# A decoder layer on eight cores: state decays in PSUM by state index, products on GpSimd, another B/C order

## The chip, the cores and the metric

One Trainium2 chip, 8 cores, one launch. Each core computes half a sequence (128 of 256 tokens) of one of four batch entries, and nothing is exchanged between cores. The metric is the device time of the slowest core in microseconds. The kernel before takes 141.55 us (median of 3 runs, 141.16 to 142.1).

## What is computed

The reference is a decoder layer in post-norm form on x (4, 256, 256) and a context (4, 256, 128):

```python
x = layernorm(x + delta_rule_attention(x))     # 16 heads of 16, recurrence over 256 steps
x = layernorm(x + ssm(context, z=x))           # state-space block, 256 channels, 16 states
x = layernorm(x + moe(x))                      # 2 shared, 16 routed experts, top 4
```

The state-space block, which the change touches, is for each channel e, state index n and step t:

```python
u     = silu(conv4(in_proj @ context))
delta = softplus(dt_proj @ dt_lo + b);   A = -exp(A_log)          # B, C, dt_lo = x_proj @ u
h[e,n,t] = exp(delta[e,t] * A[e,n]) * h[e,n,t-1] + delta[e,t] * u[e,t] * B[n,t]
y[e,t]   = sum_n h[e,n,t] * C[n,t] + D[e] * u[e,t];   y = y * silu(z)
```

Only z comes from the attention, so h can be computed beside it. All is float32.

## The kernel before, in words

Channels lie on 128 partitions in two halves (e), time on the free axis (L = 256). Every core scans the whole 256 steps (padded at the front where it owns the first half) and keeps the last OWN = 128. The 16 state indices (DS) go in NIT = 8 iterations of NS = 2. An iteration i of the stage consists of

- `decays(i)` (line 920, ScalarE): four exponentials of 128x255, one for each index and channel half, into the SBUF buffer decay[i % 2]. The first column of each stays 0 (memset in `begin`, line 1186), so one scan runs over all four stretches. It waits for scan i-2, whose buffer it takes.
- "dbu" (`state_inputs`, line 468): the product du * B of 128x1024 into the state buffer hst[i % 4], on GpSimd for the iterations of POOL_DBU (0 to 3), on VectorE for the others. From iteration 4 on it waits for the sum of iteration i-4.
- `scan(i)` (line 1121, VectorE): one TENSOR_TENSOR_SCAN of 128x1024, decay and input from SBUF, in place.
- "add" (`add_states`, line 1128, VectorE): the product of the kept 128 steps with C, 128x512, in place.
- `sum_states(i)` (line 622, TensorE): the sum over state indices in one PSUM bank, by matmuls with the identity.

At the end `y_out` (line 1134) adds D * u, and `gate_y` multiplies with silu(z).

B and C reach all partitions by way of HBM: ScalarE writes the projected rows into `rows`, SyncE sends them to scr_x (`keep_rows`, line 490), and `spread_rows(j)` (line 494) loads four quarters of four state indices each, B by line 497 and C by line 498. Quarter j serves the iterations 2j and 2j+1.

The attention runs beside this on the same engines. After a triangular solve on VectorE ("solve0" to "solve2", lines 1146 to 1180) come tile_t (ScalarE and VectorE), four quarters of products on TensorE ("UW", line 726, copied by ScalarE at line 976; "GQ", lines 740 to 751, copied by ScalarE in "top", line 960) and a recurrence of 16 chunks: ScalarE copies a state ("mv", line 988), TensorE multiplies it ("S", line 656), and so on in turn. Its end is osq, osum, ors, on, wo, ln and lnorm for the two halves j of the tokens, then z. "vt" (line 1217) transposes v on VectorE, and "vv" (line 582) copies it on GpSimd.

The order of work on each engine is not written out. `work()` (line 243) lists every piece as `op(engine, name, which, us, after, takes, frees)` with an assumed time, and `Plan.play` (line 116) places them: of the open pieces it takes the one with the least earliest start plus LATER, and among equals the one with the longest way to the end. It also assigns PSUM banks: seven of the eight are handed out (takes, frees), and one (IDLE_BANK) is for matmuls that keep TensorE busy (FILL, line 639). The engines then execute their lists in order and wait by semaphores, so a plan's assumed times have no part in the execution but through the order and the banks.

LATER (line 82) holds shifts in us of single pieces, and HOP the assumed delay between engines:

```python
k = min(open_, key=lambda k: (ways[k][0] + LATER.get(k, 0.0), -way[k]))
```

## Time and profile before

| | us |
|---|---|
| median of 3 runs | 141.55 (141.16 to 142.1) |
| profiled execution: span of its slowest core (6), which is the one shown | 133.8 |
| spans of the 8 cores in it | 127.9 to 133.8 |
| median run less the span | 7.75 |
| VectorE busy in the span | 83.8 |
| ScalarE busy | 55.0 |
| GpSimd busy | 26.3 |
| TensorE matmul busy | 102.8 |

The span goes from a core's first to its last instruction; the profile gives no other time of that execution, so what lies around the span is shown by the median of the runs. The profile shows one execution. "Busy" leaves out waiting by semaphores, but an instruction that has begun and is held up by another engine counts as busy for as long as it lasts. L468 is line 468. In a timeline a row is one instruction or several like ones merged; "[7.79 <-X]" is idle time of the engine ahead of it, and what ended it.

### The profile page before, as it was taken

How to read it: one execution, taken by the hardware profiler on the slowest of the kernel's cores; microseconds unless marked ns; L12 is line 12 of the kernel's file. 1: busy time of each engine (PE TensorE's matmuls, PEld its weight loads, DVE VectorE, ACT ScalarE, POOL GpSimd, SP SyncE). 2: the span in 40 equal slices, each digit the busy share in tenths (PEclk: the TensorE clock that was granted, in tenths of full speed). 3: DMA queues.
4: the chain of work that ended last, by engine and by line, in shares of the span. 5: the costliest groups of instructions: out<-in, count | busy, mean ns of one | idle time of the engine just before them, and what ended most of it. 6: DMA issues, size and time to landing. Idle time of an engine off the chain costs nothing.

```text
span 133.8 us, 2960 instructions; the slowest of 8 cores (127.9 to 133.8 us)
## 1 busy us (share of the span) xinstructions
PE 102.8 (77%) x1206; PEld 72.0 (54%) x1208; DVE 83.8 (63%) x145; ACT 55.0 (41%) x126; POOL 26.3 (20%) x23
## 2 busy tenths in 40 slices
PE   6599507999950499973199987679987999999950
PEld 2176207974420496641197755547634566889820
DVE  2010893289999501999999989978481987640031
ACT  3055731269900869250797687350131000505000
POOL 0000192000098209996000000000202000000001
PEclk9999975799998569999555599955999999999996
DMA  2999993000969990000000000397998000000001
GB/s 58 229 278 299 320 349 138 0 2 15 124 66 173 283 294 8 0 5 0 0 5 0 5 0 5 129 285 179 290 287 280 25 5 0 2 0 0 0 0 39
DMA packets 9095, 13.97 MB, mean 104 GB/s; under 512 B 689, under 2 KB 7035, under 8 KB 8955
## 3 DMA queue, kind: packets, MB, share of 16 engines
q1 hardware_dynamic: 9083, 13.79, 38.1%
q8 instruction: 9, 0.15, 0.5%
q14 instruction: 3, 0.02, 0.1%
HBM read 13.63 MB, written 0.16 MB: 103 GB/s over the span
## 4 chain that ended last, share of the span: by engine, by line
PE 31%; DVE 16%; DMA 11%; issue 7%; SPq 4%; ACT 3%; POOL 3%; POOLq 0%; DVEq 0%; ACTq 0%
DMA bc_b<-scr_x 9%; PE bank L841 8%; DVE hst_all L1126 8%; PE bank L819 5%; PE bank L629 4%; SPq L498 3%; PE bank L656 3%; PE bank L830 2%; POOL hst_all L468 2%; PE bank L783 2%; PE bank L740 1%; PE bank L726 1%; PE bank L639 1%; PE bank L744 1%; DMA scr_x<-rows 1%
## 5 line engine op out<-in xcount | busy, mean ns | idle before, releaser
L1126 DVE TENSOR_TENSOR_SCAN hst_all<-decay,hst_all 128x1024 f32<-128x1024 f32 x8 | 22.5, 2808 | 7.9 <-POOL hst_all L468 7.8
L639 PE MATMUL bank<-zeros 128*128 128x512 bf16 x68 | 17.8, 411 | 1.3 <-DVE zeros L1317 1.2
L930 ACT ACTIVATE decay<-delta,neg_a 128x255 f32<-128x255 f32 x32 | 13.6, 503 | 10.2 <-DVE hst_all L1126 10.0
L656 PE MATMUL bank<-mv,steps 64*32 64x16 f32 x496 | 8.0, 193 | 7.9 <-ACT mv L988 6.7
L554 POOL TENSOR_SCALAR ln_r<-ln_mv 128x1 f32<-128x1 f32 (+1 forms) x3 | 0.7, 233 | 66.1 <-DVEq L1089 34.5
L656 PEld LDWEIGHTS bank<-mv,steps 64*32 64x32 f32 x496 | 6.6, 122 | 11.7 <-ACT mv L988 8.0
L468 POOL TENSOR_TENSOR hst_all<-du,bc_b 128x1024 f32<-128x1024 f32 x4 | 11.7, 2960 | 5.6 <-DMA bc_b<-scr_x 5.6
L639 PEld LDWEIGHTS bank<-zeros 128*128 128x128 bf16 x70 | 7.1, 104 | 9.8 <-issue 2.4
L726 PE MATMUL bank<-vkp,tile_t 64*64 64x48 f32 x128 | 6.7, 289 | 6.5 <-DVE tile_t L1229 6.5
L629 PE MATMUL bank<-hst_all,const 128*128 128x256 f32 x32 | 11.2, 485 | 0.5 <-DVE hst_all L1132 0.5
L841 PE MATMUL bank<-w,hst_all 128*128 128x256 f32 (+1 forms) x50 | 11.2, 381 | 0.0
L819 PE MATMUL bank<-w,v_silu 128*128 128x352 f32 x36 | 11.1, 463 | 0.0
L710 PE MATMUL bank<-ekq,steps 64*64 64x48 f32 x128 | 5.9, 273 | 5.7 <-POOL steps L542 5.7
L726 PEld LDWEIGHTS bank<-vkp,tile_t 64*64 64x64 f32 x128 | 6.5, 207 | 7.1 <-ACT tile_t L971 7.0
L841 PEld LDWEIGHTS bank<-w,hst_all 128*128 128x128 f32 (+1 forms) x50 | 9.3, 190 | 1.3
L710 PEld LDWEIGHTS bank<-ekq,steps 64*64 64x64 f32 x128 | 5.8, 192 | 6.1 <-issue 6.1
L1043 ACT ACTIVATE hst_all<-bank 128x512 f32<-128x512 f32 (+1 forms) x7 | 3.9, 552 | 12.5 <-PE bank L830 11.9
L629 PEld LDWEIGHTS bank<-hst_all,const 128*128 128x128 f32 x32 | 7.4, 242 | 2.2 <-DVE hst_all L1132 0.6
L819 PEld LDWEIGHTS bank<-w,v_silu 128*128 128x128 f32 x36 | 6.7, 190 | 3.4
L1132 DVE TENSOR_TENSOR hst_all<-hst_all,bc_c 128x512 f32<-128x512 f32 x8 | 7.3, 927 | 0.6
L542 POOL TENSOR_SCALAR steps<-ekq,const 128x512 f32<-128x512 f32 x3 | 4.7, 1581 | 15.3 <-DVE ekq L1205 15.3
L1349 DVE SCALAR_TENSOR_TENSOR tt<-tt,bank 128x256 f32<-128x256 f32 x1 | 0.4, 420 | 10.0 <-PE bank L846 10.0
(144 smaller groups left out, 162.5 us busy)
## 6 DMA issues: line engine op xcount, KB each, us to landing
w<-in_w SPq DMA_DIRECT2D x3, 1056.0 KB, 13.4
bc_b<-scr_x SPq DMA_DIRECT2D x4, 512.0 KB, 10.8
w<-in_w SPq DMA_DIRECT2D x1, 1664.0 KB, 16.3
early<-in_b SPq DMA_DIRECT2D x1, 1584.0 KB, 9.8
w<-in_w SPq DMA_DIRECT2D x1, 1536.0 KB, 20.1
bc_c<-scr_x SPq DMA_DIRECT2D x4, 256.0 KB, 11.6
early<-in_xk SPq DMA_DIRECT2D x1, 528.0 KB, 5.9
late<-in_late SPq DMA_DIRECT2D x1, 528.0 KB, 8.8
```

Of the source, the lines that this page charges most:

```text
L468: return engine.tensor_tensor(h, du[:, :, :].unsqueeze(1).broadcast_to([P, NS, 2, L]), bc_b[:, NS * i:NS * i + NS, :].unsqueeze(2).broadca ...
L542: pool.tensor_scalar(tile_k[:, :, g, :], ekq[:, :, C:2 * C], head_swap[:, g:g + 1], None, ALU.mult).then_inc(s_tile_kp, 1)
L629: mm = pe.matmul(o[:, 0:2 * OWN].rearrange("p (e t) -> p e t", e=2), ident, hst[i % NH][:, n, :, L - OWN:L], start=(i == 0 and n == 0), st ...
L639: pe.matmul(bank[IDLE_BANK][:, 0:IDLE_N], zeros[:, 0:P], zeros[:, :], start=True, stop=True)
L656: mm = pe.matmul(out_at(half, odd, slice(to, to + TP)), steps[r, odd, place(half, c), kind, :, :].rearrange("p g n -> p (g n)"), mv[r, 2 * ...
L710: mm = pe.matmul(o[r, W3 * j:W3 * j + W3], tile_k[r, m, :, :].rearrange("p g n -> p (g n)"), ekq[r, m, :], start=True, stop=True, skip_gro ...
L726: mm = pe.matmul(slots(o, half)[r, :, c, :], tile_t[r, m, :, :].rearrange("p g n -> p (g n)"), vkp[r, m, 0:3 * C], start=True, stop=True, ...
L819: mm = pe.matmul(o[:, 0:FB], x3T[:, kt, :], w1[:, kt, FB * j:FB * j + FB], start=(kt == 0), stop=(kt == KT - 1))
L841: pe.matmul(o[:, 0:D], hT[r, f, :], w2[r, f, :], start=(f == 0), stop=False)
L930: act.activation(decay[i % 2][:, n, e, 1:L], delta[:, e, 1:L], ACT.Exp, scale=neg_a[:, e, NS * i + n:NS * i + n + 1]).then_inc(s_decay, 1)
L1126: dve.tensor_tensor_scan(h, flat(decay[i % 2][:, :, :, :]), h, 0.0, ALU.mult, ALU.add).then_inc(s_scan, 1)
L1132: dve.tensor_tensor(h, h, bc_c[:, NS * i:NS * i + NS, :].unsqueeze(2).broadcast_to([P, NS, 2, OWN]), ALU.mult).then_inc(s_hc, 1)
```

## The change

- The decays go to PSUM. Two banks, D0 and D1, are taken, and each holds one state index (two stretches of 256). `decays` now writes one index half per plan entry, 32 of them, and waits for the scan of two indices before.
- The scan is split by index: 16 scans of 128x512 that read the decay from PSUM and the input from SBUF. The last two free the banks.
- A new piece "zcol" sets the two first columns of each bank to 0 by two memsets on VectorE. The memsets of `begin` and their semaphore are gone.
- POOL_DBU is range(1, 8): GpSimd computes the products of iterations 1 to 7, VectorE that of iteration 0.
- The plan's assumed times and waits for B/C, the decays, scans, adds and sums, HOP and all of LATER are other ones. So the orders of all engines and the banks can differ anywhere.

```diff
@@ -74,21 +74,19 @@
 
 
 
-HOP = 0.15
+HOP = 0.1
 BLOCK, FETCH = 128, 3.75
 W_ENGINE = "act"
 LOADS = dict(xk=5.4, wq=.9, const=.5, ctx=.9, wv=1.0, rest=1.0, late=2.5)
-POOL_DBU = range(0, 4)
+POOL_DBU = range(1, NIT)
 LATER = {
-    ("act", "decay", 1): 1, ("act", "decay", 7): 12.3, ("act", "dt", 0): -7, ("act", "kn", 0): 3.5, ("act", "mv12", 0): 12,
-    ("act", "mv3", 0): -20.3, ("act", "mv6", 0): -1.5, ("act", "mv8", 0): -17.2, ("act", "ors0", 0): 0.6,
-    ("act", "osq0", 0): -0.3, ("act", "q", 0): 1.9, ("act", "tables", 0): 8, ("act", "tile_t", 0): -0.6,
-    ("act", "top1", 0): 1.6, ("act", "top2", 0): 0.3, ("dve", "add", 3): -0.6, ("dve", "add", 4): -1.5,
-    ("dve", "add", 6): 15.5, ("dve", "dbu", 7): 8, ("dve", "osum0", 0): -2.5, ("dve", "scan", 6): 5.5,
-    ("dve", "tile_t", 0): 2.5, ("pe", "GQ3", 0): 0.6, ("pe", "O0", 0): 0.3, ("pe", "S2", 0): 0.3, ("pe", "UW3", 0): 0.3,
-    ("pe", "beta", 0): 0.9, ("pe", "out", 3): 8, ("pe", "sum", 1): 0.4, ("pe", "sum", 2): 1.5, ("pe", "sum", 4): 37.8,
-    ("pe", "sum", 5): 241, ("pe", "turn", 0): 0.9, ("pe", "wo0", 0): 17.4, ("pe", "wo1", 0): 38.8, ("pe", "xe", 0): 3.8,
-    ("pool", "dbu", 2): 8, ("pool", "dbu", 3): 8, ("sp", "bc", 0): 4.8,
+    ("act", "P0", 0): 4.2, ("act", "UW3", 0): 0.7, ("act", "decay", 2): 1.1, ("act", "decay", 16): 0.3, ("act", "decay", 23): -7.4,
+    ("act", "decay", 30): 24.7, ("act", "mv10", 0): -14.7, ("act", "mv2", 0): -38.9, ("act", "mv5", 0): -66.7, ("act", "ors0", 0): 0.5,
+    ("act", "top1", 0): 1.8, ("act", "u", 0): 5.0, ("dve", "add", 0): 2.9, ("dve", "gated", 1): 20.4, ("dve", "lnorm", 0): 25.3,
+    ("dve", "osum1", 0): -5.8, ("dve", "scan", 7): 3.2, ("dve", "vt", 0): -3.0, ("dve", "zcol", 0): -0.9, ("pe", "GQ2", 0): 0.2,
+    ("pe", "O0", 1): 1.6, ("pe", "S1", 0): -23.1, ("pe", "S13", 0): -22.8, ("pe", "S6", 0): 1.7, ("pe", "S9", 0): -2.4,
+    ("pe", "UW2", 0): 0.3, ("pe", "UW3", 0): 1.4, ("pe", "hid", 8): -27.2, ("pe", "out", 2): 1.1, ("pe", "ssk", 0): -32.5,
+    ("pe", "sum", 4): 12.4, ("pe", "sum", 6): 27.6, ("pe", "xe", 0): -54.0, ("sp", "bc", 1): 23.6,
 }
 
 
@@ -255,7 +253,7 @@
     dtlo = op("act", "rows", 0, 1.1, [rows], frees=["xdbl"])
     neg_a = op("act", "neg_a", 0, .5, [tables])
     kept = op("sp", "rows", 0, .3, [dtlo], lag=3.3)
-    bcs = [op("sp", "bc", j, .9, [kept], lag=4.5) for j in range(NBC)]
+    bcs = [op("sp", "bc", j, 1.0, [kept], lag=3.7 + 1.7 * j) for j in range(NBC)]
     op("sp", "weights", 0, 5.0, [*bcs, ("act", "mv12", 0)])
     dt = op("pe", "dt", 0, 1.1, [dtlo], takes=["dt"], ins=4)
     dt = op("act", "dt", 0, 4.7, [dt, tables], frees=["dt"])
@@ -263,13 +261,16 @@
     du = op("pool", "du", 0, 1.3, [delta])
     zero = op("dve", "zero", 0, 1.0)
     decay, add, scan, dbu, sums = None, {}, {}, {}, {}
+    zcol = op("dve", "zcol", 0, .3, takes=["D0", "D1"], after=[du])
     for i in range(NIT):
-        decay = op("act", "decay", i, 1.75, [delta, neg_a, zero, scan.get(i - 2), decay])
         on_pool = i in POOL_DBU
-        dbu[i] = op("pool" if on_pool else "dve", "dbu", i, 2.85 if on_pool else 1.25, [du, bcs[NS * i // BCS], sums.get(i - NH), dbu.get(i - 1)])
-        scan[i] = op("dve", "scan", i, 2.35, [decay, dbu[i], scan.get(i - 1)])
-        add[i] = op("dve", "add", i, .65, [scan[i], add.get(i - 1)])
-        sums[i] = op("pe", "sum", i, 1.9, [add[i], sums.get(i - 1)], takes=["ysum"] * (i == 0), ins=4)
+        dbu[i] = op("pool" if on_pool else "dve", "dbu", i, 2.5 if on_pool else 1.25, [du, bcs[NS * i // BCS], sums.get(i - NH), dbu.get(i - 1)])
+        for k in (NS * i, NS * i + 1):
+            for e in range(2):
+                decay = op("act", "decay", 2 * k + e, .43, [delta, neg_a, zcol, scan.get(k - 2), decay])
+            scan[k] = op("dve", "scan", k, 1.18, [decay, dbu[i], scan.get(k - 1)], frees=[f"D{k % 2}"] * (k >= DS - 2))
+        add[i] = op("dve", "add", i, .68, [scan[NS * i + 1], add.get(i - 1)])
+        sums[i] = op("pe", "sum", i, 1.0, [add[i], sums.get(i - 1)], takes=["ysum"] * (i == 0), ins=4)
     silu = op("act", "silu", 0, 1.3, [decay, norms])
     y_out = op("dve", "y_out", 0, .6, [sums[NIT - 1]], frees=["ysum"])
     d = op("dve", "z", 0, .9, [lnorm])
@@ -354,7 +355,6 @@
         sp_l = sb("sp_l", [P, 2 * L])
         bc_b = sb("bc_b", [P, DS, L])
         bc_c = sb("bc_c", [P, DS, OWN])
-        decay = [sb(f"decay{i}", [P, NS, 2, L]) for i in range(2)]
         hst_all = sb("hst_all", [P, NH, NS, 2, L])
         y = sb("y", [P, 2, OWN])
         zeros = sb("zeros", [P, IDLE_N], BF16)
@@ -449,7 +449,7 @@
         s_full, s_free = sems("s_full", 8), sems("s_free", 8)
         s_act, s_dve, s_pool = sem("s_act"), sem("s_dve"), sem("s_pool")
         s_conv, s_u, s_dtlo, s_rows, s_zeros = sem("s_conv"), sem("s_u"), sem("s_dtlo"), sem("s_rows"), sem("s_zeros")
-        s_sp, s_delta, s_du, s_zero, s_decay, s_dbu = sem("s_sp"), sem("s_delta"), sem("s_du"), sem("s_zero"), sem("s_decay"), sem("s_dbu")
+        s_sp, s_delta, s_du,  s_decay, s_dbu = sem("s_sp"), sem("s_delta"), sem("s_du"), sem("s_decay"), sem("s_dbu")
         s_scan, s_hc, s_summed, s_y = sem("s_scan"), sem("s_hc"), sem("s_summed"), sem("s_y")
         s_sqk, s_sqq, s_rk, s_rq, s_k, s_q, s_eye = (sem(f"s_{n}") for n in ("sqk", "sqq", "rk", "rq", "k", "q", "eye"))
         s_beta, s_v, s_vt = sem("s_beta"), sem("s_v"), sem("s_vt")
@@ -918,17 +918,15 @@
                 link(act.activation(sp_l[:, :], sp_w[:, :], ACT.Ln))
                 act.activation(sp_w[:, :], sp_w[:, :], ACT.Identity, bias=bias_col(BI_LESS)).then_inc(s_sp, 1)
 
-            def decays(i):
-
-                if i >= 2:
-                    act.wait_ge(s_scan, i - 1)
-                else:
+            def decays(j):
+
+                k, e = divmod(j, 2)
+                if k >= 2:
+                    act.wait_ge(s_scan, k - 1)
+                elif j == 0:
                     act.wait_ge(s_delta, 1)
-                    act.wait_ge(s_zero, 2)
-                for n in range(NS):
-                    for e in range(2):
-                        act.activation(decay[i % 2][:, n, e, 1:L], delta[:, e, 1:L], ACT.Exp,
-                                       scale=neg_a[:, e, NS * i + n:NS * i + n + 1]).then_inc(s_decay, 1)
+                o = take(f"D{k}") if k < 2 else bank[turns[f"D{k % 2}"][0]]
+                act.activation(o[:, L * e + 1:L * e + L], delta[:, e, 1:L], ACT.Exp, scale=neg_a[:, e, k:k + 1]).then_inc(s_decay, 1)
 
             def step(name):
                 if name in ("k", "q"):
@@ -1118,16 +1116,28 @@
                     dve.wait_ge(s_summed, i - NH + 1)
                 link(state_inputs(dve, i))
 
-            def scan(i):
-                dve.wait_ge(s_decay, 2 * NS * (i + 1))
+            def first_columns():
+
+                for k in range(2):
+                    b_, n = turns[f"D{k}"]
+                    if n:
+                        dve.wait_ge(s_free[b_], n)
+                    dve.memset(bank[b_][:, 0:L + 1:L], 0.0).then_inc(s_full[b_], 1)
+
+            def scan(k):
+                i, n = divmod(k, NS)
+                dve.wait_ge(s_decay, 2 * (k + 1))
                 if i in POOL_DBU:
-                    dve.wait_ge(s_dbu, sum(k <= i for k in POOL_DBU))
-                h = flat(hst[i % NH])
-                dve.tensor_tensor_scan(h, flat(decay[i % 2][:, :, :, :]), h, 0.0, ALU.mult, ALU.add).then_inc(s_scan, 1)
+                    dve.wait_ge(s_dbu, sum(x <= i for x in POOL_DBU))
+                h = flat(hst[i % NH][:, n, :, :])
+                dve.tensor_tensor_scan(h, bank[turns[f"D{k % 2}"][0]][:, 0:2 * L], h, 0.0, ALU.mult, ALU.add).then_inc(s_scan, 1)
+                if k >= DS - 2:
+                    dve.wait_ge(s_scan, k + 1)
+                    free(f"D{k % 2}")
 
             def add_states(i):
                 dve.wait_ge(s_bc_c[NS * i // BCS], 16)
-                dve.wait_ge(s_scan, i + 1)
+                dve.wait_ge(s_scan, NS * (i + 1))
                 h = hst[i % NH][:, :, :, L - OWN:L]
                 dve.tensor_tensor(h, h, bc_c[:, NS * i:NS * i + NS, :].unsqueeze(2).broadcast_to([P, NS, 2, OWN]), ALU.mult).then_inc(s_hc, 1)
 
@@ -1182,8 +1192,6 @@
 
             def begin():
 
-                for k in range(2):
-                    dve.memset(decay[k][:, :, :, 0:1], 0.0).then_inc(s_zero, 1)
                 for g in range(3):
                     dve.memset(ln_mv[g][:, :, :], 1.0)
                 dve.memset(gate[:, :], 0.0)
@@ -1324,6 +1332,8 @@
                     inputs(which)
                 elif name == "scan":
                     scan(which)
+                elif name == "zcol":
+                    first_columns()
                 elif name == "add":
                     add_states(which)
                 elif name == "y_out":
```

## Rows read from the trace of the kernel before

**Rows 1.** Spans and mean granted TensorE clock of cores 0, 4 and 6
```profile
core 0: 128.3 us, clock 0.903
...
core 4: 132.9 us, clock 0.886
...
core 6: 133.8 us, clock 0.863
```

**Rows 2.** The chain that ended last: start, duration, what
```profile
37.73 12.64 DMA bc_b<-scr_x
```

**Rows 3.** SyncE's four B issues (ns, first and last start), and their landing
```profile
L497 SPq DMA_DIRECT2D bc_b<-scr_x x4: 339/504/681, 32.1 to 37.7; - x4
...
DMA to landing us min/median/max: 7.0/10.8/12.6
```

**Rows 4.** Timeline of VectorE: start us, us, what [idle before <-releaser]
```profile
52.97 4.35 DVE L1126 TENSOR_TENSOR_SCAN hst_all<-decay,hst_all 128x1024 f32<-128x1024 f32 x1 [7.79 <-POOL hst_all L468]
57.42 2.60 DVE L1132 TENSOR_TENSOR hst_all<-hst_all,bc_c 128x512 f32<-128x512 f32 x1
59.94 4.42 DVE L1126 TENSOR_TENSOR_SCAN hst_all<-decay,hst_all 128x1024 f32<-128x1024 f32 x1
64.47 0.69 DVE L1132 TENSOR_TENSOR hst_all<-hst_all,bc_c 128x512 f32<-128x512 f32 x1
65.08 2.28 DVE L1126 TENSOR_TENSOR_SCAN hst_all<-decay,hst_all 128x1024 f32<-128x1024 f32 x1
...
96.94 0.61 DVE L1138 SCALAR_TENSOR_TENSOR y<-u,const,bank 128x128 f32<-128x128 f32 x2 [0.45 <-PE bank L629]
```

**Rows 5.** GpSimd's four products: durations (ns min/median/max), then merged timelines
```profile
L468 POOL TENSOR_TENSOR hst_all<-du,bc_b x4: 2345/2576/4341, 50.5 to 59.4; 128x1024 f32<-128x1024 f32 x4
...
50.50 11.72 POOL L468 TENSOR_TENSOR hst_all<-du,bc_b 128x1024 f32<-128x1024 f32 x4 [5.60 <-DMA bc_b<-scr_x]
...
55.13 7.09 POOL L468 TENSOR_TENSOR hst_all<-du,bc_b 128x1024 f32<-128x1024 f32 x2
```

**Rows 6.** Waits (us in total, times, longest), and timelines of ScalarE and TensorE
```profile
ACT decay L930 <- DVE hst_all L1126: 10.0, 3, 5.2
...
ACT mv L988 <- PE bank L656: 2.5, 6, 0.5
...
51.12 0.48 ACT L985 ACTIVATE mv<-bank,const 128x32 f32<-128x32 f32 x2
...
57.35 1.70 ACT L930 ACTIVATE decay<-delta,neg_a 128x255 f32<-128x255 f32 x4 [3.00 <-DVE hst_all L1126]
...
66.11 1.25 ACT L960 ACTIVATE steps<-bank,const 128x512 f32<-128x512 f32 x2
...
96.53 0.42 ACT L1031 ACTIVATE v_silu<-v_silu 128x256 f32<-128x256 f32 x1 [6.11 <-DVE v_silu L1265]
...
66.26 0.41 PE L656 MATMUL bank<-mv,steps 64*32 64x16 f32 x16 [5.06 <-ACT mv L988]
```

**Rows 7.** Timeline of VectorE on core 0
```profile
47.60 4.35 DVE L1126 TENSOR_TENSOR_SCAN hst_all<-decay,hst_all 128x1024 f32<-128x1024 f32 x1 [3.44 <-POOL hst_all L468]
...
91.55 0.61 DVE L1138 SCALAR_TENSOR_TENSOR y<-u,const,bank 128x128 f32<-128x128 f32 x2 [0.52 <-PE bank L629]
```

**Rows 8.** Timelines of VectorE and GpSimd before 21 us
```profile
1.07 0.07 DVE L1186 MEMSET decay<- 128x4 f32 x2
...
15.24 0.69 DVE L1205 SCALAR_TENSOR_TENSOR ekq<-two,bank 128x512 f32<-128x512 f32 x1
16.18 0.69 DVE L1205 SCALAR_TENSOR_TENSOR ekq<-two,bank 128x512 f32<-128x512 f32 x1 [0.25 <-DVE ekq L1205]
...
16.11 4.69 POOL L542 TENSOR_SCALAR steps<-ekq,const 128x512 f32<-128x512 f32 x3 [15.29 <-DVE ekq L1205]
```

**Rows 9.** Groups by line of VectorE, 52.9 to 97.6 us
```profile
L468 DVE TENSOR_TENSOR hst_all<-du,bc_b 128x1024 f32<-128x1024 f32 x4 | 4.8, 1212 | 0.0
```

**Rows 10.** TensorE, 64 to 77 us: busy, granted clock, DMA share, GB/s
```profile
64.00:77.00 13.00, 10.72 (x248) 0.52 0.01 3
```

## The prediction

> **What bounds the kernel now.** I first looked at the spans of all cores [rows 1]. The profiled core 6 is the slowest with 133.8 us. The median of the runs is 141.55 us, so 7.75 us lie outside the span, and I leave them as they are. My sum is made inside the span and is taken off the median. About 1% (1.4 us) is what a measurement here can tell from no change.
>
> Then the chain that ended last [rows 2]. It runs over the row issues of SyncE, sits 12.64 us in a transfer of B, passes to GpSimd's first product and then to the first scan at 52.97. The timeline of SyncE [rows 3] has the four B issues, each with its C, from 32.1 to 37.7. B's landing comes 7.0 us after the issue for the first and 12.6 us after for the fourth, at 50.4. By the plan's rule (earliest start plus LATER) quarter 0, delayed by 4.8, is the fourth. It is the one that the first product needs. So VectorE sits idle for 7.79 us and GpSimd for 5.60 [rows 4, 5].
>
> Then VectorE from there [rows 4]. The first scan takes 4.35 us, the first masked product of states with C (an "add" in the plan) 2.60, the second scan 4.42. From the third on a scan takes 2.28 and an add 0.69. The difference is GpSimd. Its products end at 52.87, 55.2, 59.4 and 62.2 (the third, begun at 55.13, is the one of 4.34 us [rows 5]), and every VectorE instruction that began meanwhile ends exactly one own duration after such an end: 55.2+2.28 is 57.4, and 59.4+0.69 is 60.0. That makes 2.07+1.91+2.14 = 6.1 us of blocking.
>
> In the Trainium skill, "SBUF — State Buffer", section "Who interferes with whom", a VectorE instruction with two SBUF inputs and a GpSimd instruction that reads SBUF exclude each other for a whole instruction, and one with at most one SBUF input does not. On the first half the trace agrees, with 4.35 against 2.28 us.
>
> ScalarE stands behind this: 10.0 us of its idle time is a decay waiting for a scan [rows 6]. Since it works in order, the copies ("mv") of the attention recurrence queue behind the decay, and TensorE waits 5.06 us for one at 66.26 [rows 6]. So both chains hang on the scans, and they end together: the gated input z is ready at 96.95, and y_out begins at 96.94.
>
> Core 0 confirms the coupling [rows 7]: its first scan starts at 47.60 and y_out at 91.55, 43.95 us apart. Core 6 has 52.97 and 96.94, 43.97 apart. Core 0's span is 5.5 us shorter. What moves the scans moves the end. The rest, from y_out to the end (36.9 us), is one chain over TensorE's expert matmuls, and the change leaves it alone. The weights' DMAs wait for the copy mv12 and move with it.
>
> **The change part by part.**
>
> *B/C order.* Quarter 0 has no LATER now, so it goes first. Only quarter 1 has one, 23.6, and by the plan's rule it then goes last: 0, 2, 3, 1. Quarter 0 would land near 39.1, before GpSimd's earlier work ends at 44.9 (50.50 less 5.60 [rows 5]), so its wait is gone. Quarter 1 lands where 0 did, near 50.4. It is needed by GpSimd's dbu 2 and so by scan 4.
>
> *Front.* Silu of u gets 5.0 and the P0 copy 4.2, so u moves behind the P copies. I price B, C and delta as 0.7 us later, which quarter 0's 4 us cover. vt moves ahead of the solve's second part: GpSimd's copy goes earlier, ScalarE's tile_t later by one instruction of 512 elements, 0.7. zcol is two memsets of two columns, 0.07 by the old pair [rows 8], at most 0.7 if the banks are late by a copy. VectorE's tile_t ends at 45.2 (52.97 less 7.79 [rows 4]), and the first UW matmul, which waits for it, moves by some 0.2.
>
> *Where the scans begin.* Only decays 0 and 1 stand ahead of the UW copies in ScalarE's order. Decay 2 has 1.1 and falls behind UW2 and mv0, which end at 51.6 [rows 6]. So scan 0 runs near 47.5, but scan 1 waits for decays 2 and 3 until 52.4. The early quarter buys one scan and the first product, and not the whole 5.6 us. From scan 1 on I change the 43.97 us term by term:
>
> - Scans. Eight of 2.28 become sixteen, fifteen of them left. A decay operand from PSUM is not in the trace for a scan. From below it is half a scan, 1.14. From above, 1.30. Two-input rows of 512 elements take 0.69 with a PSUM input [rows 8] and 0.69 without (the unblocked add [rows 4]), so PSUM has no large price there, and the upper end only gives each half a fixed part of 0.15. I take 1.19, nearer to those rows: 15 x 1.19 - 18.24 = -0.4 (ends -1.1 and +1.3).
> - Products. Four of 1.21 leave VectorE after this point [rows 9] (one came back, before it): -4.85. GpSimd hides them at 2.36 each. Six after 50.4 need 14.2 us, against more than 30 us of scans.
> - Blocking of scans gone: -6.1, if a PSUM operand frees the scan. The nearest rows are the two-input ops of 512 elements with one PSUM input. One runs at 15.24 with GpSimd idle and one at 16.18 beside GpSimd's tile_k instruction, both 0.69 [rows 8]. If it did not free it, the term would be 0, or worse.
> - Blocking of adds. Both inputs of an add are still SBUF, and GpSimd now works through most of the stretch. An add that meets a product waits up to 2.1 us (1.91 was seen). Over eight adds that is 0 to 17. A product starts when the sum of four iterations before is done, 1 to 2 us after an add ends, and lasts 2.4, while the next add comes 2.4 after the last: it will often meet it. I take five meetings of 1.1: +5.5.
> - ScalarE's stalls. Four decays take 1.70, so two take 0.9, or 1.0 with hops [rows 6], inside the next scan's 1.19. There are only two one-index buffers, where there was half an iteration of slack. Each top pair (1.27) or UW (1.14) between decays now stops a scan. Five such times 1.1, half of them under an add: +2.5 (0 to +6) [rows 6]. A decay written to PSUM has no row. I take 0.40 as now, with ends 0.35 and 0.50 [rows 6].
>
> Sum: 43.97 - 0.4 - 4.85 - 6.1 + 5.5 + 2.5 = 40.6. From 52.4 that is 93.0, or 3.9 us before 96.94. The slowest core was slowest by its late B, 1 us behind the next. That is gone, and I count 0.6 for it. So 141.55 - 4.5 = **137.0 us**.
>
> The Trainium skill ("Perfetto Trace Analysis", section "Optimizing Scalar/DVE Operations") puts VectorE's fixed access cost at about 60 ns on SBUF and 125 on PSUM, which would add an estimated 16 x 65 ns = 1.0 us to the scans, and make the sum 138.0. No row here has a scan with PSUM.
>
> **The rivals.**
>
> *Both chains come free.* The adds meet few products (2 us, not 5.5), ScalarE's decays fill the 0.5 us gaps in which it waits for TensorE between mv copies [rows 6], and TensorE's clock, granted at half (1.2 GHz) from 64 to 77 after those 5 us of idling [rows 6, 10], stays at 2.4 GHz. Then -3.5 of blocking, -2.0 of stalls: 131.5. For it: 10 us of ScalarE idle. Against: GpSimd busy half of the stretch.
>
> *The blocking moves to the adds whole.* Eight adds at 1.2 (9.6, or +4.1 over my term): 141.1, no difference.
>
> *The order isn't what the change says.* Quarter 1 last, and later than 50.4. My scan 4 would start at 56.7, so 51.1 + 2.4 = 53.5 leaves 3 us. If quarter 1 came after 54 and each us past that counts, 6 us later is +3.5: 140.5. The same size holds for a bank: two of seven go to the decays, R0 to R2 and GQ0/GQ1 hold five, so the first sum waits for a copy, and dbu 4 for the sum.
>
> *Slower: ScalarE becomes the bound.* Place: the decays between 52 and 80. With one-index buffers every ScalarE instruction between decays stops a scan, the 0.5 us waits of the mv copies too: 15 x 0.5 = 7.5 beside 5 x 1.1 = 5.5, 13 in all where I have 2.5. It is slower than before once stalls pass 7.0. Half of the excess over my 2.5 gives +5.3: 142.3, and all of it 147.5. I give 144.0. For it: ScalarE has some 24 us of work in 30. Against: scans took decays within 0.4 us of slack before without a wait of VectorE.
>
> **How the numbers follow.** Forecast 0.52, both free 0.18, blocking whole 0.12, order or bank 0.06, slower 0.12. Faster by over 1%: 0.70. Within 1%: 0.18. Slower: 0.12. The range goes from the full gain to the even cases with the wide ends of scans and adds: 131.5 to 141.8.
>
> **What would show it.** Right: the first scan at or before 48 and no DMA as its releaser. Scans of 1.1 to 1.3 us even while GpSimd is busy. Adds of 0.69, some with up to 2.6. VectorE's wait for decays 1 to 4 us in all after 52.4. y_out near 93. Wrong: scans over 2 us beside a product (the port isn't freed), scan 1 well before 52 (the decay order), VectorE idle over 7 us for decays (slower), or scan 4 released by a DMA.

## The result, and the profile after

| | before | changed |
|---|---|---|
| median, first comparison | 141.82 us (4 runs) | 135.22 us (133.94 to 139.41, 4 runs) |
| median, second comparison | 142.02 us (17 runs) | 134.12 us (132.61 to 142.15, 8 runs) |
| profiled execution: span of its slowest core | 133.8 us | 131.3 us |

The ratio is 0.9428 with an interval of 0.9298 to 0.9557 in the first comparison and 0.9819 (0.9736 to 0.9903) in the second. They differ because in most executions of the kernel before (14 of 17 in the second comparison) some cores have a mean granted clock near 0.75 and the time is 141 to 143 us, while three had no such core (135.92, 136.21 and 137.19 us), and of the changed kernel's eight only one had (142.15 us). The profiled execution of before had none, so what the two profiles can explain is their 2.5 us, or 1.8%.

What such a core loses can be read where cores with and without the low clock stand in one execution: the kernel before with the B order 0, 2, 3, 1 (below). TensorE of its cores 0 and 2 (busy, granted clock, DMA share, GB/s):

```profile
95.00:120.00 25.00, 23.59 (x110) 1.00 0.15 48
```

```profile
95.00:120.00 25.00, 24.83 (x92) 0.81 0.19 61
```

From y_out to the end it takes 36.9 us on core 0 and 41.9 on core 2. So 5.0 us go with the low clock, all behind y_out, in a stretch that took 36.9 and 36.7 us in the profiles of before and changed. By this the larger part of the median's 6.6 us is that the changed kernel rarely meets the low clock. No run here shows why it doesn't.

Two of the changed kernel's cores, by span and granted clock:

```profile
core 0: 127.1 us, clock 0.901
...
core 6: 131.3 us, clock 0.892
```

The time of this execution was 134.3 us, so 3.0 us lie around the span, and not 7.75.

SyncE of the changed kernel, the four B issues and the last C issue:

```profile
34.97 0.34 SPq L497 DMA_DIRECT2D bc_b<-scr_x  x1
...
36.94 2.04 SPq L497 DMA_DIRECT2D bc_b<-scr_x  x1
...
39.50 1.56 SPq L497 DMA_DIRECT2D bc_b<-scr_x  x1
...
41.94 1.40 SPq L497 DMA_DIRECT2D bc_b<-scr_x  x1
43.38 0.53 SPq L498 DMA_DIRECT2D bc_c<-scr_x  x1
```

The plan's list is 0, 2, 3, 1, so the fourth is quarter 1. VectorE from the copy tile_t to y_out (start, duration, what, idle before):

```profile
46.08 2.97 DVE L1237 TENSOR_SCALAR tile_t<-at_g,const 128x512 f32<-128x512 f32 x2
48.99 1.24 DVE L468 TENSOR_TENSOR hst_all<-du,bc_b 128x1024 f32<-128x1024 f32 x1
...
50.27 1.22 DVE L1133 TENSOR_TENSOR_SCAN hst_all<-bank,hst_all 128x512 f32<-128x512 f32 x1
55.14 2.34 DVE L1133 TENSOR_TENSOR_SCAN hst_all<-bank,hst_all 128x512 f32<-128x512 f32 x2 [3.64 <-ACT bank L929]
59.15 1.22 DVE L1133 TENSOR_TENSOR_SCAN hst_all<-bank,hst_all 128x512 f32<-128x512 f32 x1 [1.68 <-ACT bank L929]
...
63.81 1.22 DVE L1133 TENSOR_TENSOR_SCAN hst_all<-bank,hst_all 128x512 f32<-128x512 f32 x1 [1.12 <-ACT bank L929]
...
68.94 2.34 DVE L1133 TENSOR_TENSOR_SCAN hst_all<-bank,hst_all 128x512 f32<-128x512 f32 x2 [3.11 <-ACT bank L929]
71.38 1.28 DVE L1142 TENSOR_TENSOR hst_all<-hst_all,bc_c 128x512 f32<-128x512 f32 x1
...
77.06 3.42 DVE L1142 TENSOR_TENSOR hst_all<-hst_all,bc_c 128x512 f32<-128x512 f32 x2
...
94.62 0.60 DVE L1148 SCALAR_TENSOR_TENSOR y<-u,const,bank 128x128 f32<-128x128 f32 x2
```

This answers to [rows 4]. No scan is held by a product any more. The adds are, at 71.38 (1.28 us for 0.69) and at 77.06 (3.42 for two, the longer one 2.84). What ends VectorE's idle time is ScalarE's decays, four times, 9.5 us in all. y_out begins 2.3 us earlier than on the same core before. GpSimd in the same stretch, and the durations (ns min/median/max) of all scans and adds:

```profile
46.14 2.63 POOL L468 TENSOR_TENSOR hst_all<-du,bc_b 128x1024 f32<-128x1024 f32 x1
50.94 4.66 POOL L468 TENSOR_TENSOR hst_all<-du,bc_b 128x1024 f32<-128x1024 f32 x2 [2.17 <-DMA bc_b<-scr_x]
67.45 7.42 POOL L468 TENSOR_TENSOR hst_all<-du,bc_b 128x1024 f32<-128x1024 f32 x3 [11.86 <-PE bank L629]
77.58 2.35 POOL L468 TENSOR_TENSOR hst_all<-du,bc_b 128x1024 f32<-128x1024 f32 x1 [2.70 <-PE bank L629]
```

```profile
L1133 DVE TENSOR_TENSOR_SCAN hst_all<-bank,hst_all x16: 1190/1208/1224, 50.3 to 91.0; 128x512 f32<-128x512 f32 x16
```

```profile
L1142 DVE TENSOR_TENSOR hst_all<-hst_all,bc_c x8: 657/688/2839, 60.3 to 92.5; 128x512 f32<-128x512 f32 x8
```

The scans between 68.94 and 77.1 ran beside GpSimd's products almost throughout, and no scan took over 1.224 us. GpSimd stood still for 11.86 us: the product of iteration 4 needs the first sum, and TensorE made that at 66.17, in the bank that the second GQ group had held. ScalarE shows why scan 1 came at 55.14:

```profile
49.22 0.87 ACT L929 ACTIVATE bank<-delta,neg_a 128x255 f32<-128x255 f32 x2 [1.80 <-DVE bank L1125]
51.14 1.14 ACT L974 ACTIVATE tile_w<-bank,const 128x128 f32<-128x128 f32 x4 [1.04 <-PE bank L726]
52.84 1.14 ACT L974 ACTIVATE tile_w<-bank,const 128x128 f32<-128x128 f32 x4 [0.57 <-PE bank L726]
53.86 0.48 ACT L983 ACTIVATE mv<-bank,const 128x32 f32<-128x32 f32 x2
54.20 1.70 ACT L929 ACTIVATE bank<-delta,neg_a 128x255 f32<-128x255 f32 x4
```

Decays 2 and 3 stand behind two UW copies and mv0, as the prediction read from the plan, and VectorE waits 3.64 us for them.

The chain that ended last doesn't run over these first scans. Some of its pieces between 46 and 71 us (start, duration, what):

```profile
46.08 1.34 ACT tile_t L969 x2
47.42 1.73 issue
49.16 3.65 PE bank L726 x64
...
66.60 1.16 ACT steps L958 x2
...
68.15 0.77 ACT bank L929 x2
...
70.08 1.21 DVE hst_all L1133
```

Up to 68 us it is the attention's: tile_t, the UW and GQ products on TensorE, and their copies on ScalarE. (The 1.73 us of "issue" end when VectorE's half of tile_t does, at 49.05.) Only with the decays of scan 6, which stand behind two top pairs, does the chain pass to VectorE. So of VectorE's four waits the last one, 3.11 us, lies where the end is decided.

### The profile page after: what moved, and what is told of

Same layout as the page of the kernel before. It is cut to its first block, busy times and chain, and to the rows that moved or that the text cites. A ratio compares the mean times of both kernels' runs of the same rounds, so it can differ in the third digit from the quotient of the medians.

```text
span 131.3 us, 2979 instructions; the slowest of 8 cores (127.1 to 131.3 us)
## 1 busy us (share of the span) xinstructions
PE 103.0 (78%) x1206; PEld 71.2 (54%) x1208; DVE 79.5 (60%) x150; ACT 54.9 (42%) x126; POOL 32.7 (25%) x26
## 4 chain that ended last, share of the span: by engine, by line
PE 42%; DVE 34%; issue 9%; DMA 4%; POOL 4%; ACT 4%; POOLq 0%; DVEq 0%; ACTq 0%
PE bank L841 8%; DVE hst_all L1133 7%; PE bank L819 5%; PE bank L710 5%; DMA early<-in_xk 4%; DVE two L1175 4%; PE bank L726 4%; POOL steps L542 4%; PE bank L740 3%; PE bank L783 3%; PE bank L744 3%; PE bank L674 3%; PE bank L830 2%; DVE u L1103 2%; DVE two L1168 2%
## 5 line engine op out<-in xcount | busy, mean ns | idle before, releaser
L1133 DVE TENSOR_TENSOR_SCAN hst_all<-bank,hst_all 128x512 f32<-128x512 f32 x16 | 18.8, 1208 | 9.8 <-ACT bank L929 9.5
L468 POOL TENSOR_TENSOR hst_all<-du,bc_b 128x1024 f32<-128x1024 f32 x7 | 17.1, 2457 | 16.8 <-PE bank L629 14.6
L639 PE MATMUL bank<-zeros 128*128 128x512 bf16 x68 | 19.1, 433 | 1.3 <-DVE zeros L1325 1.2
L929 ACT ACTIVATE bank<-delta,neg_a 128x255 f32<-128x255 f32 x32 | 13.8, 473 | 4.5 <-DVE hst_all L1133 2.2
L726 PE MATMUL bank<-vkp,tile_t 64*64 64x48 f32 x128 | 5.9, 262 | 6.0 <-issue 5.9
L710 PEld LDWEIGHTS bank<-ekq,steps 64*64 64x64 f32 x128 | 6.5, 212 | 5.8 <-issue 5.8
L726 PEld LDWEIGHTS bank<-vkp,tile_t 64*64 64x64 f32 x128 | 5.6, 178 | 6.8 <-issue 6.7
L629 PE MATMUL bank<-hst_all,const 128*128 128x256 f32 x32 | 8.6, 397 | 0.0
L1142 DVE TENSOR_TENSOR hst_all<-hst_all,bc_c 128x512 f32<-128x512 f32 x8 | 8.0, 1024 | 0.4 <-DVE hst_all L1133 0.2
L674 PE MATMUL bank<-early 128*128 128x256 f32 x24 | 7.4, 462 | 0.0
```

The costliest lines, as they stand in the source:

```text
L468: return engine.tensor_tensor(h, du[:, :, :].unsqueeze(1).broadcast_to([P, NS, 2, L]), bc_b[:, NS * i:NS * i + NS, :].unsqueeze(2).broadca ...
L629: mm = pe.matmul(o[:, 0:2 * OWN].rearrange("p (e t) -> p e t", e=2), ident, hst[i % NH][:, n, :, L - OWN:L], start=(i == 0 and n == 0), st ...
L639: pe.matmul(bank[IDLE_BANK][:, 0:IDLE_N], zeros[:, 0:P], zeros[:, :], start=True, stop=True)
L674: mm = pe.matmul(to, w, xT[:, kt, :], start=(kt == 0), stop=(kt == KT - 1))
L710: mm = pe.matmul(o[r, W3 * j:W3 * j + W3], tile_k[r, m, :, :].rearrange("p g n -> p (g n)"), ekq[r, m, :], start=True, stop=True, skip_gro ...
L726: mm = pe.matmul(slots(o, half)[r, :, c, :], tile_t[r, m, :, :].rearrange("p g n -> p (g n)"), vkp[r, m, 0:3 * C], start=True, stop=True, ...
```

## The experiments

Eleven variants ran, and the changed kernel again. Cores begin their front at different times, since their first loads arrive at different times (GpSimd's tile_k instruction starts between 14.1 and 18.0 us in the kernel before), and the slowest core is often the one that began last. So beside the time I give, for each kernel, the median over its eight cores of one difference that is free of it: start of y_out less start of GpSimd's tile_k instruction (line 542 of the kernel before), called D here. For core 6 before it is 96.94 - 16.11 = 80.8. It leaves out what a variant gains ahead of tile_k or behind y_out. The variants were timed in three comparisons, and the row of before has its median in each.

| kernel | median us | D, median (range) |
|---|---|---|
| before (three comparisons) | 142.02, 142.31, 141.73 | 78.2 (76.9 to 80.8) |
| changed (first profile, second profile) | 135.22, 134.12 | 76.9, 76.5 (75.8 to 77.8) |
| before, quarters 0, 2, 3, 1 | 137.66 | 76.6 (75.1 to 79.9) |
| before, quarters 0, 1, 2, 3 | 136.21 | 75.5 (75.2 to 75.7) |
| changed, quarters 1, 2, 3, 0 | 134.15 | 76.3 (74.7 to 78.3) |
| changed, quarters 0, 1, 2, 3 | 134.44 | 77.5 (76.2 to 78.1) |
| changed, decays in SBUF | 141.29 | 82.5 (80.7 to 83.6) |
| changed, products 4 to 7 on VectorE | 136.42 | 79.2 (78.3 to 80.2) |
| changed, ten decays earlier | 134.87 | 77.4 (77.0 to 77.7) |
| changed, convolution later | 133.51 | 76.6 (75.4 to 77.7) |
| the ten and eight more decays earlier, convolution later | 133.90 | 76.2 (74.4 to 78.8) |
| convolution later, six fillers | 132.99 | 77.8 (76.5 to 78.1) |
| all of these edits together | 132.30 | 74.8 (72.7 to 77.5) |

**The changed kernel again.**

> The changed kernel as it is, for a time beside the others of this call. Every theory expects 134 to 136 us. If what lies around the span is about 3 us in every run (134.3 us with a span of 131.3 in the run already seen), then the runs of the kernel before, at 141 to 142 us, have spans near 138 to 139, and the profiled one with 133.8 was quicker than most: the first theory expects that, and that the late B quarter is where the runs of the kernel before differ.

134.12 us in eight runs, and the time was 2.1 to 2.9 us over the largest span in each. The kernel before had largest spans of 138.7 to 140.4 us in 14 of 17 runs. So the offset is as expected. That the late quarter is where those runs differ was wrong: they are the 14 with cores at a clock near 0.75.

**The B order alone, in the kernel before.** With `PLAN` built as before:

```diff
+PLAN.order["sp"] = [("rows", 0), ("bc", 0), ("bc", 2), ("bc", 3), ("bc", 1), ("weights", 0), ("give", 0)]
```

> The kernel before with the B/C quarters issued 0, 2, 3, 1 and nothing else. Theory 1 (the fourth issued quarter sets the first scan, and all behind it): first product near 45, first scan near 47.5 instead of 53 on the slow cores, the end earlier by about the same, 3 to 6 us: 136 to 138 us, that is most of the whole gain. Rival (ScalarE's UW copies and the attention hold the end anyway): the first scan moves, the end by under 1.5 us.

The first scan moved to 46.2 to 49.3 on all cores, where it was 47.6 to 53.0. The median fell by 4.4 us, to 137.66, within the expected 136 to 138. But 11 of the 12 executions had cores with a clock near 0.76, so the median can't be set beside the changed kernel's, and I read D: 1.6 us less than before. The one execution without such a core took 133.16 us, where before had 135.92 to 137.19. On core 0 GpSimd waited 6.40 us for quarter 1. Hence the order of use:

```diff
+PLAN.order["sp"] = [("rows", 0), ("bc", 0), ("bc", 1), ("bc", 2), ("bc", 3), ("weights", 0), ("give", 0)]
```

> The kernel before with the quarters in order of use, 0, 1, 2, 3, and nothing else. With 0, 2, 3, 1 its core 0 had GpSimd waiting 6.4 us for quarter 1 and a scan 2.3 us for that product. Theory 1: that wait goes, so from the first scan to y_out it takes 43 us or less on all cores, scan 0 stays near 47 to 49, and the time is 1 to 2 us under that with 0, 2, 3, 1 (137.66 median): 136. Then the B order alone, in the kernel before, is worth as much as the whole change on undisturbed cores. Rival: the first scan is held again by slower transfers, no difference to 0, 2, 3, 1.

GpSimd, then VectorE, on core 4 of this kernel:

```profile
43.56 11.91 POOL L469 TENSOR_TENSOR hst_all<-du,bc_b 128x1024 f32<-128x1024 f32 x4
```

```profile
46.20 4.36 DVE L1127 TENSOR_TENSOR_SCAN hst_all<-decay,hst_all 128x1024 f32<-128x1024 f32 x1 [2.32 <-POOL hst_all L469]
53.18 4.44 DVE L1127 TENSOR_TENSOR_SCAN hst_all<-decay,hst_all 128x1024 f32<-128x1024 f32 x1
...
89.56 0.60 DVE L1139 SCALAR_TENSOR_TENSOR y<-u,const,bank 128x128 f32<-128x128 f32 x2
```

The four products run without a wait for B, and the scans are still held (4.36 and 4.44). From scan 0 to y_out it takes 43.4 to 44.6 us, so "43 or less" failed by a little. D is 75.2 to 75.7 on all cores. This is 2.7 less than before and 1.0 to 1.4 less than the changed kernel. One line of order gives the stretch up to y_out more than the whole change does. Its median stays at 136.21, which decides nothing beside 134.12: in its profile two cores with a clock of 0.77 and 0.78 took 41.8 us from y_out to the end, the six others 36.7 to 36.8, and all six of its executions had such cores. The longest span of the six others is 130.1 us, where the changed kernel's slowest cores have 131.3 and 129.9.

**The order back, in the changed kernel** (1, 2, 3, 0).

> The changed kernel with the quarters issued 1, 2, 3, 0 as before. Theory 1: quarter 0 lands near 51 or later, the first product and scan 0 wait for it (scan 0 at 53 or later instead of 50.3), yet scan 1 waits for its decays until 55 anyway, so it costs 1 to 3 us in the profiled run and more in runs whose transfers are slow: 137 to 139 us. Rival (the B order has no part in the gain): 135 to 136 us.

134.15 against 134.12: the expectation of 1 to 3 us failed. Scan 0 is later as expected (48.7 to 52.4 us over the cores, for 46.6 to 50.3), and yet nothing is lost. VectorE on core 2, then its TensorE:

```profile
43.28 0.88 DVE L1238 TENSOR_SCALAR tile_t<-at_g,const 128x512 f32<-128x512 f32 x2
49.77 1.23 DVE L469 TENSOR_TENSOR hst_all<-du,bc_b 128x1024 f32<-128x1024 f32 x1 [5.54 <-DMA bc_b<-scr_x]
```

```profile
44.67 3.65 PE L727 MATMUL bank<-vkp,tile_t 64*64 64x48 f32 x64 [5.93 <-ACT tile_t L970]
```

tile_t takes 0.88 us here, on all eight cores, and 2.97 in the changed kernel (on seven; 1.75 on core 0), where GpSimd's product 1 begins 0.06 us behind it at 46.14. TensorE's UW matmuls wait for tile_t: 49.16 there, 44.67 on this core, which is 3.1 and 1.4 us after the start of tile_t. So the early quarter lets a product start that nobody needs before 56 us, and this costs the attention's chain 1.7 to 2.1 us. My reading is that this, and ScalarE's decays, eat what the early scan 0 gains; no run holds back product 1 alone.

**Order of use in the changed kernel.**

> The changed kernel with the quarters in order of use, 0, 1, 2, 3, in place of 0, 2, 3, 1. GpSimd waited 2.2 us for quarter 1 in the first profile and 0.8 to 8 on other cores, but VectorE waited only for decays. Theory 1 (the decays gate scans 1 to 6, not quarter 1): products 2 and 3 start at 46 to 48, y_out and the time stay within 0.5 us. Rival (quarter 1 last costs what the order in use would give): 1 to 3 us quicker.

134.44: no gain, as theory 1 had it. Products 1 to 3 then run back to back from 46.24 for 8.42 us, and on core 6 VectorE's own product 0, with two SBUF inputs, is held behind one of them (3.36 us instead of 1.24), so scan 0 came at 52.49.

**The PSUM operand.** The same orders, the decays in two SBUF buffers:

```diff
+        dec = [sb(f"dec{i}", [P, 2 * L]) for i in range(2)]
...
-                o = take(f"D{k}") if k < 2 else bank[turns[f"D{k % 2}"][0]]
+                if k < 2:
+                    take(f"D{k}")
+                o = dec[k % 2]
...
-                dve.memset(bank[b_][:, 0:L + 1:L], 0.0).then_inc(s_full[b_], 1)
+                dve.memset(dec[k][:, 0:L + 1:L], 0.0).then_inc(s_full[b_], 1)
...
-                dve.tensor_tensor_scan(h, bank[turns[f"D{k % 2}"][0]][:, 0:2 * L], h, 0.0, ALU.mult, ALU.add).then_inc(s_scan, 1)
+                dve.tensor_tensor_scan(h, dec[k % 2][:, :], h, 0.0, ALU.mult, ALU.add).then_inc(s_scan, 1)
```

> The changed kernel with the decays in two SBUF buffers of one state index in place of the two PSUM banks (the banks stay reserved, and every engine's order is the same). Theory 1 (the PSUM operand frees the scan from GpSimd): scans that begin beside a product take up to 3.5 us instead of 1.22, four to six of them, 1.2 us on average: plus 4 to 7 us, 139 to 142 us. Rival (PSUM has no part; what was gained is the order and the split): all scans 1.2 us and the time within 1 us of the changed kernel.

141.29 us, a ratio of 1.0332 (1.0220 to 1.0443) to the kernel before where the changed kernel had 0.9819, so 7.2 us more in the median, and 5.6 to 6.0 in D. VectorE on core 6:

```profile
54.38 5.07 DVE L1136 TENSOR_TENSOR_SCAN hst_all<-dec,hst_all 128x512 f32<-128x512 f32 x3 [3.69 <-ACT dec L932]
...
67.99 5.15 DVE L1136 TENSOR_TENSOR_SCAN hst_all<-dec,hst_all 128x512 f32<-128x512 f32 x2 [3.11 <-ACT dec L932]
73.24 2.59 DVE L1145 TENSOR_TENSOR hst_all<-hst_all,bc_c 128x512 f32<-128x512 f32 x1
```

Two scans take 5.15 us beside products, where the changed kernel's two at 68.94 take 2.34. The orders are the same and only the place of the operand differs, so this shows the mechanism.

**Seven products on GpSimd.** Products 4 to 7 back on VectorE, each ahead of its scans:

```diff
+for _i in range(4, NIT):
+    PLAN.order["pool"].remove(("dbu", _i))
+    PLAN.order["dve"].insert(PLAN.order["dve"].index(("scan", NS * _i)), ("dbu", _i))
+POOL_DBU = range(1, 4)
```

> The changed kernel with the products of iterations 4 to 7 computed by VectorE ahead of their scans, as in the kernel before, and 1 to 3 by GpSimd. VectorE gets 4 x 1.22 = 4.9 us of work and loses the 2.7 us in which adds waited for GpSimd's products. Theory 1 (VectorE's order bounds the stretch from 67 us on): 1.5 to 3 us slower than the changed kernel, near 136. Rival (VectorE waits 9.5 us for decays in any case, so its own work is free): within 0.7 us of the changed kernel's 134.

136.42, 2.3 us above the changed kernel, and D is higher by 2.3 to 2.7: theory 1, and half of the 4.85 that left VectorE. On cores 0 and 3 no add is held any more (the longest takes 0.69 to 0.75 us, for 2.84), which gives back part of it.

**ScalarE's order of the decays.** In `PLAN.order["act"]`:

```diff
+_behind(("decay", 1), 2, 3)
+_behind(("UW0", 0), 4, 5)
+_behind(("mv0", 0), 6, 7)
+_behind(("top0", 0), 8, 9, 10, 11)
```

(`_behind` places these decays behind the named piece; they are taken out of their old places.)

> The changed kernel with ten decays moved ahead in ScalarE's order: 2 and 3 before the first UW copies, 4 and 5 before the second, 6 and 7 before the first top pair, 8 to 11 behind it. Theory 2 (VectorE's 9.5 us of waiting for decays is ScalarE's order, and it is on the path): scans 1 to 5 end 3 to 4 us earlier, ScalarE is held less by scans later, and the time falls by 1 to 2.5 us. Rival (the first sum waits for the bank that the copy of the second GQ group frees near 65, so the product of iteration 4 and all from scan 8 on stay where they are): VectorE's waiting moves from decays to GpSimd, gain under 0.7 us.

134.87, no gain. VectorE on core 6:

```profile
55.59 1.22 DVE L1143 TENSOR_TENSOR_SCAN hst_all<-bank,hst_all 128x512 f32<-128x512 f32 x1 [0.96 <-ACT bank L939]
...
69.25 2.34 DVE L1143 TENSOR_TENSOR_SCAN hst_all<-bank,hst_all 128x512 f32<-128x512 f32 x2 [6.66 <-ACT bank L939]
```

Scan 3 comes at 55.59 instead of 59.15, and scan 6 where it was: its decays stand behind two top pairs. The four waits (0.46, 0.96, 1.36 and 6.66 us) add up to 9.4, as before the edit: they have only moved to scan 6. The rival's outcome, though by decays and not by GpSimd. It also fits the chain above: what scans 1 to 5 gain is not where the end is decided.

**The front.** The convolution behind qn, and its matmuls behind ssq:

```diff
+for _e, _x, _y in (("dve", ("conv", 0), ("qn", 0)), ("pe", ("xe", 0), ("ssq", 0))):
+    PLAN.order[_e].remove(_x)
+    PLAN.order[_e].insert(PLAN.order[_e].index(_y) + 1, _x)
```

> The changed kernel with the convolution (VectorE) and its matmuls (TensorE) put back behind the q normalisation and behind ssq, as before. On core 6 kn came 1.04 us later than before, as it stands behind the convolution, and GpSimd's tile_k and all P matmuls follow it. Theory 1: tile_k, P and the solve start about 1 us earlier, and the time falls by 0.5 to 1.2 us. Rival (the front's start differs between cores by the arrival of the first loads by more than that, and something else sets the slowest one): no difference.

133.51, 0.6 us under the 134.12 and at the low end of what was expected. GpSimd's tile_k instruction begins at 13.6 us (median of the cores) instead of 14.9, and D stays. The runs of the two (132.77 to 133.63, and 132.61 to 134.37 but for the two longest) overlap and are of different comparisons, so 0.6 us is hardly more than they can tell. Its ratio is 0.9377 (0.9341 to 0.9412).

**More decays, and fillers** (matmuls that only keep TensorE busy). On top of the moved convolution, either the ten decays above and eight more (12 to 15 behind top1, 16 and 17 behind mv6, 18 and 19 behind mv7), or fillers:

```diff
+FILL.update({("S9", 0): 1, ("S11", 0): 1, ("S13", 0): 1, ("wo0", 0): 3})
```

> The changed kernel with the convolution behind the q normalisation, the ten decays moved ahead, and four more behind the second top pair, two behind mv6 and two behind mv7. Theory 2 (ScalarE's order of decays is on the path once the stall isn't merely moved to scan 6): the wait of 6.7 us before scan 6 goes, scan 8 starts when the product of iteration 4 is ready, near 70 on the slow cores, and mv15 and y_out come 1 to 2 us earlier than with the convolution moved alone (133.51): 132 to 132.5. Rival (the attention's own chain of UW3, GQ3, top3 and the last copies sets mv15): mv15 moves by under 0.5 us, 133.2 to 133.6.

> The changed kernel with the convolution behind the q normalisation and six more keep-busy matmuls on TensorE: one each ahead of S9, S11 and S13 and three ahead of wo0, where TensorE waits. wo0 and wo1 took 4.0 us at the half clock (8 instructions), against 0.25 each at full clock. Theory 3 (the clock falls after TensorE's thin stretch from 78 to 85, and wo1 and the first sums stand on the path): granted clock near 1.0 at 85 to 90, wo0 and wo1 in 2.1 to 3 us, time 0.5 to 1.2 us less than 133.51. Rival: too few to keep the clock, no difference.

> All three edits together on the changed kernel: convolution behind the q normalisation, decays led, six keep-busy matmuls. If theories 2 and 3 both hold: 131 to 132 us. If neither: 133.5, as with the convolution moved alone.

The decays gave 133.90 (131.13 to 134.86), which decides nothing. With scan 6's wait down to 2.27 us on the slow core 0, another comes up there: scan 8, at 69.58, waits 2.58 us for GpSimd's product, which waits for the first sum.

The fillers gave 132.99, 0.5 us less, but what lies around the span was 1.9 to 2.15 us in these runs and 2.4 to 3.0 in those with the convolution moved alone, and neither D nor the largest spans fell. The eight wo matmuls took 3.62 us on core 6, for 4.01 in the changed kernel and 3.65 with the convolution moved. The rival's outcome. TensorE in the last 14 us ahead of y_out, in the changed kernel and with all edits together, core 6 (busy, granted clock, DMA share, GB/s):

```profile
80.62:94.62 14.00, 10.94 (x128) 0.76 0.84 231
```

```profile
73.60:87.60 14.00, 11.46 (x197) 0.88 0.79 223
```

The 0.76 stands on all cores of the changed kernel, on all with the convolution moved and on seven of eight with the fillers; with all edits five of eight cores have 0.88, and a D of 72.7 to 75.6, where the other three have 74.3 to 77.5. All of these edits together gave 132.30, with a ratio of 0.9322 (0.9268 to 0.9375), against 0.9428 for the change in a comparison of the same kind. It is the quickest version by median and by D (74.8). Which of the edits it owes this to is not separated.

## Why the prediction was right, and where not

The forecast was 137.0 us, the measured median 135.22. The sum inside the span said 3.9 us up to y_out and 0.6 for the slowest core. Measured were 2.3 up to y_out on core 6 and 2.5 in the span. The median's 6.6 us have another part, the 5.0 us that go with a low clock behind y_out, and the forecast did not have it. So the nearness of 137.0 to 135.22 is luck in part: the gain by the mechanism was put at nearly twice its size, and a gain that nobody forecast made up for it. y_out was forecast for 93.0 and came at 94.62, with scan 1 2.7 us late and the stretch from there 1.1 us shorter than forecast. What holds is the mechanism of the scans and the place of the waits. Point by point:

- *Offset.* "7.75 us lie outside the span" was wrong. It is 3.0. A single profile was compared with a median of other runs, and the other 5 us lie inside the spans of those runs, behind y_out.
- *B order.* Right: 0, 2, 3, 1, the first scan released by no DMA, and quarter 1 there at 50.94 for 50.4 forecast. The first scan came at 50.27 on core 6 and not by 48.
- *Front.* Priced at 0.2 us for the first UW matmul, it was 3.9 (45.28 to 49.16). 1.0 is kn behind the convolution (16.28 instead of 15.24), 0.7 the P matmuls (6.63 instead of 5.94), 0.4 a pair of the solve's products beside GpSimd's copy (2.35 instead of 1.97), and 1.8 the hold of tile_t by product 1. vt adds nothing here: its 0.6 us moved from behind the solve into it. The step that the first UW matmul "moves by some 0.2" failed, as it didn't ask what the early product collides with, and the convolution ahead of kn was not priced at all.
- *Where the scans begin.* The mechanism was right: scan 1 waits for decays behind the UW copies. It was 55.14, not 52.4, by the front.
- *Scans.* 1.21 for 1.19. Right, and free beside products: 141.29 without the PSUM operand. The 1.0 us more that was estimated from a dearer access to PSUM did not come: the median scan takes 1.208 us, and 1.211 from SBUF.
- *Products off VectorE.* The term was 4.85. Undone, it was worth 2.3 in time.
- *Blocking of adds.* 8 x 1.024 less 8 x 0.69 is 2.7 us, where I had 5.5. The step "A product starts when the sum of four iterations before is done, 1 to 2 us after an add ends" failed in its second half. The first sum came only at 66.17, since its bank was the GQ products' until then, GpSimd idled for 11.86 us, and its last four products sat in 12.5 us, so that only two adds were held.
- *ScalarE's stalls.* After scan 1 they were 1.68 + 1.12 + 3.11 = 5.9 us, where I had 2.5 with ends of 0 and 6. This was the term of the slower rival, and its place was right. Its point of decision, 7.0, was not reached by the term. By the sign that was to show it ("VectorE idle over 7 us for decays", where 1 to 4 after 52.4 was to be right) it was: 2.74 + 5.91 = 8.65 us after 52.4, scan 1's wait among them. Yet the kernel was not slower, as these waits, but for the last, lie beside the attention's chain and not on it. The prediction took the whole stretch from scan 1 on for VectorE's; up to 68 us it is TensorE's and ScalarE's.
- *Sum.* From scan 1 to y_out 39.5 us, for 40.6 forecast. With the measured terms it would be 43.97 - 0.1 - 4.85 - 6.1 + 2.7 + 5.9 = 41.5. Of the 2.0 between, 1.5 is VectorE's other idle time, which fell from 4.1 to 2.6 us, and 0.6 is that scans in a row overlap in the profile: the fifteen fill 17.55 us and not 15 x 1.21.
- *Slowest core.* The late B is gone from it, but cores 5 and 6 are now slowest by their own late front (tile_k at 17.1 us instead of 14.5 on core 0). The 0.6 was not a gain that can be shown.

The rival of the order had a condition, quarter 1 later than 50.4 by more than its slack, which core 6 did not meet, and the order cost nothing in the changed kernel (134.44 in order of use). Its price was also mis-added: 6 us later less the slack of 3.2 is 2.8, not 3.5. Its second half, the bank, came true: the first sum waited for a bank and dbu 4 for the sum, with 11.86 us of idle GpSimd. It cost little, since scan 6 waited for its decays at the same time. Nowhere had I asked whether the B order alone would do as much. It would, up to y_out.

## What to carry to other kernels

Before moving work to GpSimd, find out which of VectorE's operands can lie in PSUM. Here, with seven products on GpSimd, that one choice was worth 7.2 us of the median and 5.6 to 6.0 up to y_out. When a transfer comes earlier, list what it lets start and which instruction of another engine that start can hold: a product nobody needed for 10 us delayed the attention by 2. A wait of an engine counts only where the chain that ends last passes over it: earlier decays for scans 1 to 5 gained nothing. And try the cheapest part of a change alone, with a measure that is free of each core's own start.

## What the runs showed of the hardware

- A scan of 512 elements takes 1.21 us with its decay in PSUM (a two-input product of the same size takes 0.69), and 1.21 to 1.22 from SBUF. Its operand's place costs nothing with GpSimd idle. Beside GpSimd's products it takes up to 3.31 us with the decay in SBUF and at most 1.224 with it in PSUM.
- An exponential of 128x255 on ScalarE took 0.469 us (median of 32) into PSUM and 0.492 into SBUF in the kernel before.
- With a granted clock of 0.81 instead of 1.00 in the expert matmuls, the stretch from y_out to the end took 41.8 us instead of 36.8, on cores of one execution.
- A TENSOR_SCALAR with one SBUF tensor is not free of GpSimd: the pair tile_t (128x512 each) took 0.88 us alone, 1.19 beside a copy on GpSimd in the kernel before, and 2.97 beside its product. The Trainium skill ("SBUF — State Buffer", section "Who interferes with whom") has both halves: at most one SBUF input doesn't contend, unless it is an op such as `tensor_scalar` that can enter a two-port mode when its operands meet that mode's conditions. The scans show the first half, tile_t is as the second has it; the prediction had left the second out.
